# Two stacked grouped-convolution blocks: transposes split over two row tiles of TensorE

**Profiler page.** One profiled execution on the slowest core, in us unless ns is written; L12 is line 12 of the kernel. 1 busy time (PEld: TensorE's weight loads), 2 busy tenths in 40 slices (PEclk: granted clock), 3 DMA queues, 4 the chain that ended last, 5 costly groups with the idle time before them and its releaser, 6 DMA issues.

```text
span 2316.1 us, 67353 instructions
## 1 busy us (share of the span) xinstructions
PE 2156.5 (93%) x26146; PEld 1576.0 (68%) x26146; DVE 1982.8 (86%) x2135; ACT 1725.1 (74%) x2307; POOL 6.9 (0%) x9
## 2 busy tenths in 40 slices
PE   4999999999999999999999999999999999999996
PEld 2667667766766776766766776677667676677665
DVE  5998888888888888888888888888888888888894
ACT  1777777777777777777777777777777777777774
POOL 1000000000000000000000000000000000000000
PEclk7999999999999999999999999999999999999999
DMA  4688888887888888888888888888888888888855
GB/s 105 171 240 227 230 234 224 229 232 226 229 235 225 230 232 231 230 227 235 227 228 232 226 228 233 226 229 234 227 230 230 233 225 230 232 227 228 232 172 168
DMA packets 259740, 514.61 MB, mean 222 GB/s; under 512 B 25984, under 2 KB 26240, under 8 KB 259712
## 3 DMA queue, kind: packets, MB, share of 16 engines
q1 hardware_dynamic: 155264, 308.68, 53.1%
q10 hardware_dynamic: 104448, 205.54, 27.1%
HBM read 205.84 MB, written 205.52 MB: 178 GB/s over the span
## 4 chain that ended last, share of the span: by engine, by line
PE 65%; ACT 17%; issue 13%; DVE 2%; DMA 1%; ACTq 1%; SPq 0%; DVEq 0%
PE ps L300 13%; PE ps L278 12%; PE ps L327 10%; PE ps L292 10%; ACT out_sb L430 9%; PE ps L322 8%; PE ps L315 5%; PE ps L268 5%; ACT mid_sb L419 4%; ACT xt_sb L389 4%; PE ps L296 2%; DVE acc_sb L601 1%; DMA q_sb<-acc_sb 1%; ACTq L384 0%; SPq L201 0%
## 5 line engine op out<-in xcount | busy, mean ns | idle before, releaser
L601 DVE SCALAR_TENSOR_TENSOR acc_sb<-h_sb,taps_sb,acc_sb 128x784 f32<-128x784 f32 x2048 | 1957.9, 1030 | 289.0 <-ACT h_sb L399 282.7
L430 ACT ACTIVATE out_sb<-ps 112x1024 f32<-112x1024 f32 (+1 forms) x512 | 441.9, 915 | 279.9 <-PE ps L327 279.9
L419 ACT ACTIVATE mid_sb<-ps 128x896 f32<-128x896 f32 (+1 forms) x512 | 394.1, 821 | 204.8 <-PE ps L300 204.8
L327 PE MATMUL ps<-ident_sb,mid_sb 128*112 128x128 f32 x3584 | 446.5, 276 | 0.0
L268 PE MATMUL ps<-ident_sb,x_sb 112*128 112x112 f32 x3584 | 432.3, 261 | 13.1 <-DMA x_sb<-x 8.0
L389 ACT COPY xt_sb<-ps 128x896 f32<-128x896 f32 (+1 forms) x512 | 418.3, 818 | 15.5 <-PE ps L268 15.4
L300 PEld LDWEIGHTS ps<-ident_sb,x_sb 112*128 112x128 f32 x3584 | 346.0, 141 | 104.0 <-issue 104.0
L327 PEld LDWEIGHTS ps<-ident_sb,mid_sb 128*112 128x112 f32 x3584 | 384.1, 134 | 33.7 <-issue 0.2
L300 PE MATMUL ps<-ident_sb,x_sb 112*128 112x112 f32 x3584 | 399.5, 263 | 0.0
L268 PEld LDWEIGHTS ps<-ident_sb,x_sb 112*128 112x128 f32 x3584 | 374.3, 143 | 17.9 <-issue 10.0
L399 ACT ACTIVATE h_sb<-ps,shift_c 128x448 f32<-128x448 f32 (+1 forms) x512 | 287.9, 589 | 67.1 <-PE ps L278 36.3
(11 more groups left out here) (61 smaller groups left out, 161.6 us busy)
## 6 DMA issues: line engine op xcount, KB each, us to landing
x_sb<-x SPq DMA_DIRECT2D x128, 896.0 KB, 6.1
out<-out_sb ACTq DMA_DIRECT2D x128, 896.0 KB, 4.8
q_sb<-acc_sb SPq DMA_DIRECT2D x1024, 98.0 KB, 4.8
x_sb<-x SPq DMA_DIRECT2D x128, 672.0 KB, 6.6
out<-out_sb ACTq DMA_DIRECT2D x128, 672.0 KB, 4.8
out_sb<-w SPq DMA_DIRECT2D x1, 128.0 KB, 6.0
ident_sb<-ident SPq DMA_DIRECT2D x1, 64.0 KB, 2.0
out_sb<-w SPq DMA_DIRECT2D x4, 16.0 KB, 4.7
```

Source lines behind the costliest of these rows:

```text
L327: tr = pe.matmul(ps[0:TILE, r, P * t:P * (t + 1)], mid_sb[:, uz, r, cut], ident_sb[:, :], start=False, stop=True, is_transpose=True, skip_ ...
L419: nc.scalar.activation(mid_sb[:, uw, 2 * pair:2 * pair + 2, a:b], ps[:, 2 * pair:2 * pair + 2, 0:b - a], ACT.Relu).then_inc(mid_ready, 1)
L430: nc.scalar.activation(dst.rearrange("p t (r c) -> p r t c", c=P), src, ACT.Relu).then_inc(o_ready, 1)
L601: nc.vector.scalar_tensor_tensor(out=total, in0=window, scalar=taps_sb[:, n, k:k + 1], in1=total, op0=ALU.mult, op1=ALU.add).then_inc(taps ...
```

**Starting point.**

| what | before |
|---|---|
| median of 3 runs | 2317.45 us (2316.55 to 2318.51) |
| the profiled execution's own time | 2318.2 us |
| its span | 2316.1 us |
| mean granted TensorE clock, share of full speed | 0.991 |
| PE busy | 2156.5 us (93%) |
| PEld busy | 1576.0 us (68%) |
| DVE busy | 1982.8 us (86%) |
| ACT busy | 1725.1 us (74%) |
| HBM read and written | 205.84 MB and 205.52 MB, 178 GB/s |

**Reference program.**

```python
h = group_conv1x1(x, w1, b1)            # 512 -> 128 channels, 8 groups
h = relu(bn(h, bn1))
h = channel_shuffle(h, 8)
h = bn(depthwise3x3(h, dw_w, dw_b), bn2)
h = bn(h, bn3)
h = bn(group_conv1x1(h, w2, b2), bn4)   # 128 -> 512 channels, 8 groups
x = relu(x + h)
```

**Modification.** x now lies in SBUF with even image rows on partitions 0 to 55 and odd ones on partitions 64 to 119, and its loads are two DMAs for each part. Each transpose becomes two on half of the partitions, with row tiles of 64 that write different PSUM banks at the same time. In `transposes` the even rows go to one bank and the odd rows to the next, so the transposed x is kept by even and odd rows, and layer 0's `conv1` runs over all even rows and then over all odd rows. In `mid_part` and `out_part` the halves have to meet in one bank; they go through the banks in the crossed order of `CROSSED`, and TensorE waits for its own first pass over two banks before the second. A semaphore increment by TensorE stands behind these waits. The second transposes of part 1 and their copy stand ahead of `out_part` of part 1.

```diff
+HALF = P // 2
+CROSSED = ((0, 1), (2, 3), (1, 0), (3, 2))
...
-        x_sb = sb("x_sb", [TILE, UNITS, TILES, C])
-        xt_sb = sb("xt_sb", [P, CHUNKS, UPIX])
+        x_sb = sb("x_sb", [P, UNITS, TILES, C])
+
+        xt_sb = sb("xt_sb", [P, CHUNKS, 2, TILES * W])
...
-                sp.dma_start(x_sb[:, u, t:t + n, :], x_v[v][:, t:t + n, :]).then_inc(x_loaded[u][part], 16)
+                for r in range(2):
+                    sp.dma_start(x_sb[HALF * r:HALF * r + W, u, t:t + n, :], x_v[v][r][:, t:t + n, :])\
+                      .then_inc(x_loaded[u][part], 16)
...
+                pe.sem_inc(t_begun, 1)
                 first, n = PARTS[part]
                 for k in range(2):
                     c = 2 * pair + k
                     for t in range(n):
-                        tr = pe.transpose(ps[:, bank + k, TILE * t:TILE * (t + 1)],
-                                          x_sb[:, uv, first + t, P * c:P * (c + 1)], ident_sb[0:TILE, 0:TILE])
+                        for r in range(2):
+                            rows = slice(HALF * r, HALF * r + W)
+                            tr = pe.transpose(ps[:, bank + r, W * (n * k + t):W * (n * k + t + 1)],
+                                              x_sb[rows, uv, first + t, P * c:P * (c + 1)], ident_sb[rows, rows])
...
-                for c in range(CHUNKS):
+                for k, cs in enumerate(CROSSED):
+                    if k >= 2:
+
+                        pe.wait_ge(mid_half, 4 * w + 2 * part + k - 1)
+                        pe.sem_inc(t_begun, 1)
                     for t in range(n):
-                        tr = pe.matmul(ps[:, c, TILE * t:TILE * (t + 1)],
-                                       x_sb[:, uw, first + t, P * c:P * (c + 1)], ident_sb[0:TILE, 0:TILE],
-                                       start=False, stop=True, is_transpose=True, skip_group_check=True)
-                    if c % 2 == 1:
-                        tr.then_inc(mid_filled, 1)
+                        for r, c in enumerate(cs):
+                            rows = slice(HALF * r, HALF * r + W)
+                            tr = pe.matmul(ps[:, c, TILE * t + W * r:TILE * t + W * (r + 1)],
+                                           x_sb[rows, uw, first + t, P * c:P * (c + 1)], ident_sb[rows, rows],
+                                           start=False, stop=True, is_transpose=True, skip_group_check=True)
+                    tr.then_inc(mid_half if k < 2 else mid_filled, 1)
...
-                for r in range(CHUNKS):
+                for k, cs in enumerate(CROSSED):
+                    if k >= 2:
+
+                        pe.wait_ge(o_half, 4 * z + 2 * part + k - 1)
+                        pe.sem_inc(t_begun, 1)
                     for t in range(n):
                         cut = slice(TILE * (first + t), TILE * (first + t + 1))
-                        tr = pe.matmul(ps[0:TILE, r, P * t:P * (t + 1)], mid_sb[:, uz, r, cut], ident_sb[:, :],
-                                       start=False, stop=True, is_transpose=True, skip_group_check=True)
-                    if r % 2 == 1:
-                        tr.then_inc(o_filled, 1)
+                        for h, c in enumerate(cs):
+                            rows = slice(HALF * h, HALF * (h + 1))
+                            tr = pe.matmul(ps[0:TILE, c, P * t + HALF * h:P * t + HALF * (h + 1)],
+                                           mid_sb[rows, uz, c, cut], ident_sb[rows, rows],
+                                           start=False, stop=True, is_transpose=True, skip_group_check=True)
+                    tr.then_inc(o_half if k < 2 else o_filled, 1)
...
                     transposes(s, u, i, 1, 0, 6, free)
+                    transposes(s, u, i, 1, 1, 4, (xt_ready, 4 * s + 2))
                 if late:
                     out_part(s, u, i, 1, (mid_ready, 4 * w + 4) if mid else (o_ready, 4 * z + 2))
                 if here:
-                    transposes(s, u, i, 1, 1, 4, (xt_ready, 4 * s + 2))
                     if isinstance(s, int) and s == 0:
                         prepare()
                         pe.wait_ge(bias_ready, 1)
-                    conv1(0, 0, xt_sb, (xt_ready, 4 * s + 3), None)
-                    conv1(0, 1, xt_sb, (xt_ready, 4 * s + 4), None)
+                    for part in range(2):
+                        conv1(0, part, xt_sb[:, :, part, :], (xt_ready, 4 * s + 4), None)
...
-                    act.wait_ge(c1_filled[0], 2 * (v - 1) + part + 1)
-                a, b = span(part)
-                nc.scalar.copy(xt_sb[:, 2 * pair:2 * pair + 2, a:b], ps[:, bank:bank + 2, 0:b - a])\
+                    act.wait_ge(c1_filled[0], 2 * v)
+                first, n = PARTS[part]
+                nc.scalar.copy(xt_sb[:, 2 * pair:2 * pair + 2, :, W * first:W * (first + n)].rearrange("p k r x -> p r k x"),
+                               ps[:, bank:bank + 2, 0:2 * n * W].rearrange("p r (k x) -> p r k x", k=2))\
                   .then_inc(xt_ready, 1)
...
+                if n == 0:
+
+                    rows, size = slice(1 + ROWS * uv + part, 1 + ROWS * (uv + 1), 2), TILES * W
+                else:
+                    a, b = span(part)
+                    rows, size = slice(1 + ROWS * uv + a // W, 1 + ROWS * uv + b // W), b - a
```

More of the change, by code:

```diff
@@ L59, in conv_stack_kernel @@
 def conv_stack_kernel(nc, x, cols, w1, w2, masks, ident, out):
-    x_v = x.rearrange("n (u t r) w c -> (n u) (r w) t c", u=UNITS, t=TILES)
+    x_v = x.rearrange("n (u t r) w c -> (n u) r w t c", u=UNITS, t=TILES)
     out_v = out.rearrange("n (u t r) w c -> (n u) (r w) t c", u=UNITS, t=TILES)
@@ L135, in conv_stack_kernel @@
         x_loaded = [[sem(f"x_loaded_{u}_{part}") for part in range(2)] for u in range(UNITS)]
+        t_begun = sem("t_begun")
         t_filled = sem("t_filled")
@@ L142, in conv_stack_kernel @@
         q_moved = [[sem(f"q{n}_moved_{slot}") for slot in range(2)] for n in range(LAYERS)]
+        mid_half = sem("mid_half")
         mid_filled = sem("mid_filled")
         mid_ready = sem("mid_ready")
+        o_half = sem("o_half")
         o_filled = sem("o_filled")
@@ L149, in conv_stack_kernel @@
         Q_DMAS = 16 * (P // QUAD)
+        X_DMAS = 16 * 2
         def halved(s, u, i, lag):
@@ L260, in transposes @@
                 if pair == 0:
-                    pe.wait_ge(x_loaded[uv][part], 16 * (img + 1))
+                    pe.wait_ge(x_loaded[uv][part], X_DMAS * (img + 1))
                 if free is not None:
                     pe.wait_ge(*free)
+                pe.sem_inc(t_begun, 1)
                 first, n = PARTS[part]
@@ L275, in conv1 @@
                     pe.wait_ge(*free)
-                a, b = span(part)
                 for c in range(CHUNKS):
-                    mm = pe.matmul(ps[QUAD * c:QUAD * (c + 1), 6 + part, 0:b - a], w1_sb[:, n, c, :],
-                                   src[:, c, a:b], start=True, stop=True)
+                    mm = pe.matmul(ps[QUAD * c:QUAD * (c + 1), 6 + part, 0:src.shape[-1]], w1_sb[:, n, c, :],
+                                   src[:, c, :], start=True, stop=True)
                 mm.then_inc(c1_filled[n], 1)
@@ L297, in mid_part @@
                               start=False, stop=False, skip_group_check=True)
-                for c in range(CHUNKS):
+                for k, cs in enumerate(CROSSED):
+                    if k >= 2:
+                        pe.wait_ge(mid_half, 4 * w + 2 * part + k - 1)
+                        pe.sem_inc(t_begun, 1)
                     for t in range(n):
-                        tr = pe.matmul(ps[:, c, TILE * t:TILE * (t + 1)],
-                                       x_sb[:, uw, first + t, P * c:P * (c + 1)], ident_sb[0:TILE, 0:TILE],
-                                       start=False, stop=True, is_transpose=True, skip_group_check=True)
-                    if c % 2 == 1:
-                        tr.then_inc(mid_filled, 1)
+                        for r, c in enumerate(cs):
[4 more added lines that the diff above has]
+                    tr.then_inc(mid_half if k < 2 else mid_filled, 1)
             def out_part(s, u, i, part, free):
-                uz, slot = (u - LAG_OUT) % UNITS, (u - LAG_OUT) % 2
+                z, uz, slot = s - LAG_OUT, (u - LAG_OUT) % UNITS, (u - LAG_OUT) % 2
                 if part == 0:
@@ L346, in step @@
                 if back:
-                    src = mid_sb[:, (u - LAG_C1) % UNITS, :, :]
                     free = (h_ready[0], 2 * s) if active(s, 1) else (h_ready[1], 2 * v)
-                    conv1(1, 0, src, (mid_ready, 4 * v + 2), free)
-                    conv1(1, 1, src, (mid_ready, 4 * v + 4), None)
+                    for part in range(2):
+                        a, b = span(part)
+                        conv1(1, part, mid_sb[:, (u - LAG_C1) % UNITS, :, a:b], (mid_ready, 4 * v + 2 * part + 2), free)
+                        free = None
                 if late:
@@ L396, in h_part @@
                     act.wait_ge(taps_done[n], LATER_TAPS * (v - 2))
```

(12 more changed lines are left out.)

**Forecast.** It took VectorE to bound the kernel once TensorE was relieved: 1982.8 us of VectorE work plus 62.5 us of idle ends, 2045 us, plus 50 us of remaining h waits gave 2095 us, range 2035 to 2200 in 8 of 10 cases.

**Effect.** Change in run time: +9.1%.

The changed kernel takes 2527.07 us (median of 4 runs, 2520.13 to 2534.96) against 2317.0 us before: a ratio of 1.0908, 95% interval 1.087 to 1.0946. The forecast was 2095 us.

The account below looks back on a forecast made before the run.

Parts of the forecast that it names:

- TensorE sets the pace, and halves on two row tiles run side by side: Middle of the run: TensorE busy 477 of 500 us; two row tiles overlap as the 32-row matmuls on four do.
- Two halves cost about 66 ns, so TensorE saves 570 us: Three transpose groups: 10752 at 119 ns, 1278 us, become 710 us; TensorE falls to about 1590 us busy.
- The 33 ns an instruction: Issue rate with weight load, taken from the 32-row matmuls on four row tiles: 239.1/7168 = 33 ns each.
- The sum, 2095 us, as if twice the instructions cost only their issue: Whole kernel: a 2045 us floor of VectorE work and idle ends, plus 50 us of h waits.
- The waits that TensorE has for its own first pass, ahead of the crossed halves, give back little: Eight new waits a unit between crossed halves lie behind a whole round of other halves; little given back.
- VectorE is next, with 50 us of waits for h left: After TensorE, VectorE bounds: 1982.8 us of work; of 282.7 us idle, mostly h waits, a fifth, 50 us, stays.
- The way to be slower, halves that do not overlap, 2440 us: TensorE saves nothing and eight waits a unit add 123 us, near 2440 us; chance of slower 0.09.

Follow-up runs that it names:

- the filler: Changed kernel with TensorE's loop written out, plus the second pair of part 0's transposes done three times over, ahead of the wait for ScalarE: 2434.18 us, ratio 1.0524.

**Why the prediction was wrong.**

The kernel became 210 us slower because TensorE's program grew, not because its matmuls did. Splitting each transpose took the loop body for four units from 1632 to 2304 weight loads and matmuls, and a body of that length is fetched anew in every round: TensorE stood still for 256 us in all waiting for instructions, mostly 4 to 7 us at the loop's first matmul and some 2 us more a little later, and mostly ran at half its clock for some microseconds behind a long wait. The kernel before fetched 0.31 MB of instructions in the whole run, the changed one 5.96 MB, and each of its 68 issue waits of more than 1 us ended 1.2 to 2.2 us after a packet of instructions had landed. Shown by runs: with TensorE's loop written out, so that it never jumps back, the changed kernel took 2327.69 us in place of 2527.07; with 14 jumps in place of 29, 2374.02 us; and the kernel before, with no edit but a loop body of twice the length, went from 2316.72 to 2418.82 us (one run) with the same waits at the loop's start, while written out in full it took 2316.18 us with none.

This agrees in part with the Trainium skill, page "Runtime: NRT & Kernel Launch", section "Instruction fetch mechanics": the store of instructions is a FIFO refilled in blocks of 16 KiB, and a taken branch whose target is outside the window of two blocks forces a fetch before the engine goes on. The blocks are in the trace (5.96 MB in 364 packets, 16.4 KB each), and so are the waits behind the jumps. A window of two blocks does not fit this trace: a body of 1632 loads and matmuls was held, and that is some 105 KB, estimated from the 3.38 MB that 52292 of them took when written out. The same section of the Trainium skill gives TensorE 2048 instructions; here a body of 1856 loads and matmuls, with some waits and increments between, was already fetched again. The measurement decides.

Point by point:

- *TensorE sets the pace, and halves on two row tiles run side by side.* The second is right: a pair of halves took 84.5 ns where a whole transpose took 119 ns. The first is right in part. With the loop written out, an undisturbed unit (full clock, no wait for instructions) takes 15.87 us in the changed order, 17.54 us before; but with the split in the output part alone it stayed at 17.4 to 17.6 us, with longer waits for ScalarE, which therefore holds the pace too.
- *Two halves cost about 66 ns, so TensorE saves 570 us.* Right in kind, too large. In that undisturbed unit the 84 pairs took 7.10 us at full clock, which is the 84.5 ns a pair: a saving of 34 ns, by 10752 some 370 us. The 33 ns an instruction came from matmuls that four row tiles share, and two row tiles do not reach it: 42 ns a half. On the page of the changed kernel, with stretches at half clock in it, the transposes fell only from 1278 to 1037 us, and TensorE was busy 2032 us, not 1590.
- *The sum, 2095 us, as if twice the instructions cost only their issue.* This step failed. It counted engine time, and the number of instructions entered only as 33 ns each; that a loop's code may have to be fetched again in every round was nowhere in it. The jumps were worth 199 us, and 85 us of waits for instructions remained without them.
- *The waits that TensorE has for its own first pass, ahead of the crossed halves, give back little.* Right for TensorE itself: in that unit the 56 crossed halves of x took 2.45 us and the 56 uncrossed ones 2.31 us. But the fixed order with ScalarE, for which the sum had only a part of its 50 us, took more. In that unit the transposes are 2.8 us shorter than before, and the waits for ScalarE grew from 0.76 to 2.03 us. With the split in the output part alone, TensorE's transposes there fell by 139 us, and a unit still took 17.4 to 17.6 us, with waits for ScalarE's output copies up from 57.9 to 120.4 us.
- *VectorE is next, with 50 us of waits for h left.* Over the run it was not reached: those waits grew from 282.7 to 421.4 us, as h comes behind the late TensorE. In the undisturbed unit VectorE was busy 14.99 of 15.87 us, so there it stood close.
- *The granted clock* was not in the forecast. It was 0.991 before, 0.876 after and still 0.902 without the jumps. It falls to half behind many waits for instructions, and also without them: with the loop written out, 46 of the 117 units in the middle had no such wait in them or in the unit ahead, and 21 of these had a lowered clock all the same, at 16.96 us a unit. Behind a wait of 1.52 us for ScalarE such a fall was seen; that these waits cause it was not shown.
- *The way to be slower, halves that do not overlap, 2440 us.* It had the direction for the wrong reason: they overlap.

Put together: the undisturbed unit is 1.67 us shorter, some 214 us over 128 units, so that at its pace the kernel would take some 2103 us, close to the forecast. That is an estimate, and no run had that time; that it lies so close is partly luck, as the saving of 570 us was too large and the longer waits for ScalarE were hardly counted. Without the jumps the kernel took 2327.69 us, nearly the time before. The trace of that run parts most of the difference: over 117 units in the middle, 186 us are lost against 15.87 us a unit, 119 us of them in the 39 units that have a wait for instructions (81 us are the waits themselves), and 59 us in 42 units with a lowered clock and no such wait, half of which come right behind a unit that has one. The jumps add the other 199 us.

What stays open is what lowers the clock in the units with no wait for instructions near. Filling the gap ahead of the wait for ScalarE did not settle it: the filler brought so many more instructions that the waits for these rose to 173 us and the kernel to 2434.18 us.

**What to carry to other kernels.**

Before splitting instructions in two, count the instructions of the loop body on that engine, and look at the bytes of the instruction queue: here a body that is held showed 0.31 MB in the whole run and one that is not showed 3.9 to 6.0 MB, and a kernel can lose more to that than the finer tiles gain. Idle time ended by "issue" ahead of the first instruction of a loop is the mark of it; a run with the loop written out, or with twice the body, tells in one go what it costs. Written out, the program can still wait for its instructions, as the 85 us here show. A wait on TensorE is to be priced with the stretch at half clock that may stand behind it: here a microsecond of wait for instructions cost 1.1 to 1.3 us.

**What the runs showed of the hardware.**

- A loop of 1632 loads and matmuls ran on TensorE with 0.31 MB of instructions fetched in all; one of 1856 cost 5.11 MB. The limit for this program lies between.
- A jump back to code that is not held costs more than the fetch of the body. Against the written-out program, which moved 4.83 MB, 14 jumps moved 0.59 MB more and 29 jumps 1.13 MB more: some 40 KB a jump, which fits code fetched beyond the loop's end and thrown away, though no run showed what those bytes were.
- A straight program can starve TensorE too. At 3.38 MB in 2314 us (1.46 GB/s) no matmul waited for instructions; at 4.83 MB in 2328 us (2.07 GB/s) there were 85 us of issue waits, and at 5.36 MB in 2420 us (2.21 GB/s) 173 us. What sets the limit, the fetch alone or the data transfers beside it, wasn't tried.
